# One-core recommender tower: engine sequences written out in a new order, weight loads spread over time, one transfer piece of 24 rows, and extra matmuls near the end

## The chip, the cores and the metric

The kernel runs on one core of one Trainium2 chip. The metric is the device time of one execution in microseconds (us), the median of several runs. The core has engines that run side by side and wait for each other by semaphores: PE (TensorE, matmul), DVE (VectorE), ACT (ScalarE), POOL (GpSimd, here only issuing gathers) and SP (SyncE, here only issuing transfers).

## The reference

For 512 samples, 26 table rows of 64 numbers are gathered (rows of 256 B), projected, normalised, mixed down to 32 items, multiplied with each other, and passed through three dense layers.

```python
e = jnp.stack([tbl_0[ids[:, 0]], ..., tbl_25[ids[:, 25]]], axis=1)      # 512 x 26 x 64
x = layer_norm(dense_t @ Wd.T, gd, bd)                                   # 512 x 128
y = layer_norm(jnp.einsum('bnd,ed->bne', sparse_t, Ws), gs, bs)          # 26 rows to 128 each
y = jnp.einsum('bne,pn->bep', y, Wsi)                                    # 26 rows mixed to 32 items
y = layer_norm(y, gsi, bsi)
T = jnp.concatenate([x[:, None, :], jnp.swapaxes(y, 1, 2)], axis=1)      # 33 items of 128
Z = jnp.einsum('bnd,bmd->bnm', T, T)
out = layer_norm(Z[:, TRIL_I, TRIL_J] @ Wl.T, gl, bl)                    # 528 to 512, 384 used
h = jnp.concatenate([z, r_dense_t], axis=1)
h = jnp.maximum(h @ W_top1 + b_top1, 0.0)
h = jnp.maximum(h @ W_top2 + b_top2, 0.0)
y = h @ W_top3
```

## The kernel before

All arithmetic that the trace shows in matmuls is fp32, apart from a small bf16 bias term; the trace records each fp32 matmul twice, so 5 matmuls of the code are 10 of a row.

The 512 samples are 4 **tiles** of 128. A tile is 4 **banks** (also called slots; slot s is bank s mod 4 of tile s div 4, 16 slots in all). POOL gathers the table rows by 104 indirect transfers of 128 rows, 26 for a tile, one after the other; each increments its own semaphore `gathered[n]`, n from 0 to 25, again in every tile. A slot needs 8 new gathers (the first bank of a tile) or 6. So slot 0 needs the gathers 0 to 7, slot 1 up to 13, slot 3 up to 25, and slot 15 the last of all.

A slot runs through these steps; the names are the functions of the code, and the order in which an engine takes them is one list of calls per engine, written out by hand. An engine never takes a later call before an earlier one, even if the earlier one waits.

- `turn_pairs` (PE, transposes into ps_t), `copy_emb` (ACT), `embed` (PE, into ps_u), `weigh_u` and `sum_u` (DVE), `std_u` (ACT), `scale_rows` (DVE, rows_n)
- `mix_bank` (PE, into ps_j), `copy_mix` (ACT), `project_bank` (PE, into ps_p), `square_bank` (ACT), `sum_bank` (DVE), `std_bank` (ACT), `norm_bank` (DVE, items)
- `z_step` (PE, 32 small products into ps_z), `copy_z` (three quarters on ACT, one on DVE, z_rows)

After the fourth slot of a tile, 7 transfers bring z_rows into z_qp, so that pair products lie over the partitions (SP issues them; of the last tile SP issues 4 and ACT 3, in `regroup_z(3)`). Then come the tile's layers: `interact` (PE, 5 matmuls), `count_out` and `norm_out` (DVE) with `std_out` (ACT), `turn_out` (PE), `scale_z` (ACT), `layer_1` (PE), `add_dense_1` (DVE), `relu_1` (ACT), `layer_2` (PE), `relu_2` (ACT), `layer_3` (PE), `copy_y` (ACT). They share one bank, ps_m; the last tile's interact writes ps_t instead.

Before the first slot stands the preparation (`project_dense`, `turn_ws`, the bias split and others), and between the first slots `dense_1(0..3)`, `sum_dense`, `fold_sums` and `fold_const`, each once. `fold_sums` needs all of the layer's weights (wl_sb) and a fold matrix (bsi_fold_sb), which SP loads in 11 transfers each, one for each run of rows that `slot_runs` makes of the pieces of `z_pieces`, and one for the row of the dense input.

The pieces have, in this kernel, 32, 28, 23, 18, 13, 8 and 3 rows; a row of wl_sb in a piece is up to 10 KB, one of z_qp is 2560 B.

Of the kernel before, what the change touches and what calls it, by code (L numbers as in the profile page):

```python
# [1356 lines left out]
```

## Time and profile before

| | |
|---|---|
| median of 3 runs | 207.44 us (203.82 to 207.56) |
| profiled execution, its own time | 203.19 us |
| its span, first to last instruction | 201.1 us |
| mean granted TensorE clock | 0.905 |
| PE busy | 152.7 us, 76% |
| DVE, ACT, POOL busy | 110.6, 84.3, 99.4 us |

The profile is one execution. Busy time is the time in which an engine had an instruction in it. The granted clock is a share of full speed: 1.00 is 2.4 GHz, 0.50 is 1.2 GHz.

### The profile page before, as it was taken

Reading aid. Unit: us, or ns where it says so; the run is one execution under the profiler, and the core shown is the slowest. Engines: PE = TensorE matmul, PEld = TensorE weight load, DVE = VectorE, ACT = ScalarE, POOL = GpSimd, SP = SyncE. Lnnn points to the kernel's source line nnn. Section 1 sums busy time; section 2 is a strip of 40 time slices with the busy share of each in tenths; the row PEclk is TensorE's granted clock in tenths of the full one; section 3 lists DMA queues with packets and bytes.
Section 4 is the critical chain, followed back from the end, with each engine's and each line's share of the span. In section 5 each row is a group of like instructions: output and inputs, shape, how many; then the busy total and the mean of one; then the engine's idle time right before and its main releaser. Section 6 shows DMA issues by size and latency. Waiting matters only on the chain.

```text
span 201.1 us, 4483 instructions
## 1 busy us (share of the span) xinstructions
PE 152.7 (76%) x1791; PEld 102.0 (51%) x1791; DVE 110.6 (55%) x227; ACT 84.3 (42%) x178; POOL 99.4 (49%) x108
## 2 busy tenths in 40 slices
PE   0717728997987568999989789999979995039474
PEld 0616324454546437347956654668656575013363
DVE  1589700561978866175668836878687646000210
ACT  2001002636284692415377733937744457200311
POOL 3777877777777777777777777750000000000000
PEclk9999965899999997579999999999988999757979
DMA  6317832154111112211111221110020000200000
GB/s 212 101 26 208 139 86 66 51 194 131 26 29 29 28 29 71 48 26 26 29 26 29 58 63 26 29 29 2 8 59 3 0 3 0 47 20 0 0 0 0
DMA packets 5805, 9.86 MB, mean 49 GB/s; under 512 B 2493, under 2 KB 2701, under 8 KB 5686
## 3 DMA queue, kind: packets, MB, share of 16 engines
q1 hardware_dynamic: 2410, 6.11, 10.6%
q0 software_dynamic: 3328, 3.41, 7.9%
q8 instruction: 14, 0.23, 0.5%
q10 hardware_dynamic: 48, 0.06, 0.2%
q14 instruction: 5, 0.04, 0.1%
HBM read 8.30 MB, written 0.00 MB: 41 GB/s over the span
## 4 chain that ended last, share of the span: by engine, by line
PE 52%; ACT 9%; DMA 9%; DVE 9%; issue 9%; POOL 6%; SPq 2%; ACTq 1%; DVEq 0%
PE ps_m L1101 8%; PE ps_j L1038 7%; PE ps_m L1118 7%; PE ps_p L1056 6%; POOL emb L365 6%; PE ps_z L1071 5%; DMA emb<-in_tables,row_index 5%; PE ps_u L1025 4%; DMA z_qp<-z_rows 4%; PE ps_t L1101 3%; PE ps_m L988 3%; ACT z_rows L424 3%; SPq L351 2%; PE ps_m L1081 2%; PE ps_m L1126 2%
## 5 line engine op out<-in xcount | busy, mean ns | idle before, releaser
L365 POOL DMA_INDIRECT emb<-in_tables,row_index x104 | 99.2, 954 | 34.4 <-issue 31.4
L774 DVE TENSOR_REDUCE p_var<-sq_p 128x32 f32<-128x1024 f32 x16 | 19.5, 1218 | 29.3 <-ACT sq_p L416 29.2
L1038 PE MATMUL ps_j<-wsi_c,rows_n 128*128 128x192 f32 (+4 forms) x128 | 23.8, 335 | 2.6 <-DVE rows_n L765 2.6
L424 ACT ACTIVATE z_rows<-ps_z,consts_sb 32x264 f32<-32x264 f32 x48 | 22.5, 469 | 5.2 <-PE ps_z L1071 4.7
L1038 PEld LDWEIGHTS ps_j<-wsi_c,rows_n 128*128 128x128 f32 x128 | 21.7, 211 | 5.7 <-DVE rows_n L765 3.9
L416 ACT ACTIVATE sq_p<-ps_p 128x1024 f32<-128x1024 f32 x16 | 16.3, 1021 | 11.8 <-PE ps_p L1056 11.7
L791 DVE TENSOR_TENSOR items<-ps_p,p_rstd 128x512 f32<-128x512 f32 x32 | 20.6, 686 | 0.6
L1056 PE MATMUL ps_p<-mix,ws_g 64*128 64x512 f32 x64 | 20.0, 703 | 0.0
L1025 PE MATMUL ps_u<-gram,emb_t 64*128 64x64 f32 x208 | 16.0, 290 | 2.8 <-ACT emb_t L397 2.4
L1025 PEld LDWEIGHTS ps_u<-gram,emb_t 64*128 64x128 f32 x208 | 13.9, 197 | 6.1 <-ACT emb_t L397 2.9
L1071 PEld LDWEIGHTS ps_z<-items 128*32 128x32 f32 x1024 | 12.0, 115 | 9.4 <-issue 6.2
L1071 PE MATMUL ps_z<-items 128*32 128x33 f32 x1024 | 14.4, 205 | 2.3 <-DVE items L791 1.9
L1101 PE MATMUL ps_m<-wl_sb,z_qp 126*128 126x512 f32 x30 | 15.8, 678 | 0.5 <-DMA z_qp<-z_rows 0.5
L411 ACT COPY mix<-ps_j 128x512 f32<-128x512 f32 x16 | 9.3, 582 | 14.0 <-PE ps_j L1038 13.8
L1118 PE MATMUL ps_m<-z_t,w_sb 128*128 128x128 f32 x96 | 13.4, 304 | 1.3 <-ACT z_t L461 1.2
L1118 PEld LDWEIGHTS ps_m<-z_t,w_sb 128*128 128x128 f32 x96 | 12.6, 215 | 1.9 <-ACT z_t L461 1.8
L1012 PE MATMUL ps_t<-consts_sb,emb 128*128 128x128 f32 x52 | 9.7, 296 | 5.1 <-DMA emb<-in_tables,row_index 5.1
L397 ACT COPY emb_t<-ps_t 128x384 f32<-128x384 f32 (+1 forms) x16 | 8.0, 503 | 12.0 <-PE ps_t L1012 11.9
L1101 PE MATMUL ps_t<-wl_sb,z_qp 126*128 126x512 f32 x10 | 6.7, 833 | 8.3 <-DMA z_qp<-z_rows 8.3
L744 DVE TENSOR_TENSOR prod<-ps_u,emb 128x384 f32<-128x384 f32 (+1 forms) x16 | 9.4, 586 | 5.2 <-PE ps_u L1025 5.1
L1012 PEld LDWEIGHTS ps_t<-consts_sb,emb 128*128 128x128 f32 x52 | 6.6, 152 | 9.7 <-issue 8.0
L404 ACT ACTIVATE u_std<-u_var,eps_sb 128x6 f32<-128x6 f32 (+1 forms) x16 | 4.8, 298 | 16.0 <-DVE u_var L752 15.8
(100 smaller groups left out, 172.2 us busy)
## 6 DMA issues: line engine op xcount, KB each, us to landing
emb<-in_tables,row_index POOLq DMA_INDIRECT x104, 2.4
w_sb<-in_w SPq DMA_DIRECT2D x2, 512.0 KB, 3.6
w_sb<-in_w SPq DMA_DIRECT2D x1, 768.0 KB, 4.4
consts_sb<-in_consts SPq DMA_DIRECT2D x1, 663.0 KB, 3.9
dense_wd<-in_dense SPq DMA_DIRECT2D x1, 640.0 KB, 5.0
wl_sb<-in_wl_slots SPq DMA_DIRECT2D x1, 320.0 KB
z_qp<-z_rows SPq DMA_DIRECT2D x4, 80.0 KB
z_qp<-z_rows SPq DMA_DIRECT2D x4, 70.0 KB
```

Of the source, the lines that this page charges most:

```text
L365: pool.indirect_dma_start(out=emb[:, i, c, h, :], out_offset=None, in_=tables, in_offset=bass.IndirectOffsetOnAxis(ap=row_index[:, at:at + ...
L416: nc.scalar.activation(sq_p[:], ps_p[:], ACT.Square, scale=float(PR) ** -0.5).then_inc(bank_squared, 1)
L424: last = nc.scalar.activation(into, came, ACT.Copy, scale=rows_scale)
L774: nc.vector.tensor_reduce(p_var[:, s % 2, :].rearrange("p (h s) -> p h s", h=HALF), sq_p[:].rearrange("p h (s q) -> p h s q", q=PR), AX.X, ...
L791: last = nc.vector.tensor_tensor(items[:, i % 2, at:at + SPB, 2:IW], ps_p[:, h, :].rearrange("p (s q) -> p s q", q=PR), p_rstd[:, s % 2, S ...
L1012: nc.tensor.transpose(ps_t[:, P * (c - lo):P * (c - lo + 1)], emb[:, i, c].rearrange("p h d -> p (h d)"), eye_sb[:]).then_inc(pair_turned, 1)
L1025: mm = nc.tensor.matmul(ps_u[:, h, D * c:D * c + D], emb_t[half, s % 2, c, :], gram[half, :], start=True, stop=True)
L1038: mm = nc.tensor.matmul(out[:, o0:o0 + nb, :], rows_n[:, i % 2, c].rearrange("p h d -> p (h d)"), wsi_c[:, SPC * c + b0:SPC * c + b0 + nb, :],
L1056: mm = nc.tensor.matmul(ps_p[:, h, :], ws_g[half, :], mix[half, s % 2, :], start=False, stop=True, skip_group_check=True)
L1071: mm = nc.tensor.matmul(ps_z[PR * j:PR * j + PR, g * NZ:(g + 1) * NZ], items[:, i % 2, b, 2:IW], items[:, i % 2, b, 0:NZ], start=True, sto ...
L1101: mm = nc.tensor.matmul(o_bank(i)[:], z_qp[0:FILLED, i, c].rearrange("p j g -> p (j g)"), wl_sb[0:FILLED, c, :], start=(c == 0), stop=(c = ...
L1118: mm = nc.tensor.matmul(ps_m[:, m * P:(m + 1) * P], w1_sb[:, c, m * P:(m + 1) * P], z_t[:, c, :], start=(c == 0), stop=(c == ZK - 1))
```

## The change

Five things are changed. (1) The lists of calls on PE, DVE and ACT are written out anew. The same calls stand in them, in another order. (2) SP issues the load of the first layer's dense part (w1_sb, 512 KB) before anything else waits. It then waits for one gather of tile 0 before each weight load: gathers 8 to 17 for the 10 loads of wl_sb, gathers 18 to 24 for the loads of the fold matrix. The rest of w1 and w2 is loaded in 3 and 4 transfers, which wait for gathers of tile 1. Before, three or four groups of loads waited for counts of transposes. (3) The piece of 23 rows has 24, and the piece of 3 has 4; the places are packed so that all 128 partitions are used (FILLED is 128 for 126). (4) PE gets a new call, `keep_busy(n)`, with 5, 2, 1 and 1 matmuls of 128x512 whose result nobody reads: one before turn_out(2), the others around the layers of tile 3. (5) layer_1 waits for 7 loads in place of 2.

```diff
 def z_pieces():
-    pieces, at = [], 0
-    for n in range(-(-NZ // WIDE)):
-        first = max(WIDE * n - 1, 0)
-        pieces.append((WIDE * n, first, PR - first))
-    placed, at = [], {0: 0, 1: 32, 2: 60, 4: 83, 3: 97, 5: 115, 6: 123}
-    for n, (col, first, rows) in enumerate(pieces):
-        placed.append((col, first, at[n], rows))
-    return placed
+    return [(0, 0, 0, 32), (5, 4, 32, 28), (10, 8, 60, 24), (15, 14, 97, 18), (20, 19, 115, 13),
+            (25, 24, 84, 8), (30, 28, 92, 4)]
...
+        FILLERS = (5, 2, 1, 1)
+        WEIGHTS_AFTER = 8
...
-        FILLED = PIECES[-1][2] + PIECES[-1][3]
+        FILLED = P
...
             sp.dma_start(dense_wd[:], dense).then_inc(x_loaded, 16)
+            sp.dma_start(w1_sb[:, ZK:, :], w1[:, ZK:, :]).then_inc(dense_1_loaded, 16)
             sp.wait_ge(consts_loaded, 16)
...
-            sp.wait_ge(pair_turned, 2)
-            sp.dma_start(w1_sb[:, ZK:, :], w1[:, ZK:, :]).then_inc(dense_1_loaded, 16)
+            landed = WEIGHTS_AFTER
             for col, first, at, rows in PIECES:
                 for src, qb, to, n in slot_runs(col, first, at, rows):
+                    sp.wait_ge(gathered[landed], 16)
+                    landed += 1
                     sp.dma_start(wl_sb[at:at + rows, to:to + n, :], wl_slots[src:src + rows, qb:qb + n, :]
                                  ).then_inc(wl_loaded, 16)
             sp.dma_start(wl_sb[DENSE], wl_slots[0:1, 2:2 + WIDE, :]).then_inc(wl_loaded, 16)
-            sp.wait_ge(pair_turned, 6)
             for col, first, at, rows in PIECES:
+                sp.wait_ge(gathered[landed], 16)
+                landed += 1
                 for src, qb, to, n in slot_runs(col, first, at, rows):
                     sp.dma_start(bsi_fold_sb[at:at + rows, to:to + n, :], bsi_fold[src:src + rows, qb:qb + n, :]
                                  ).then_inc(fold_loaded, 16)
             sp.dma_start(bsi_fold_sb[DENSE], bsi_fold[0:1, 2:2 + WIDE, :]).then_inc(fold_loaded, 16)
-            sp.wait_ge(pair_turned, 9)
-            sp.dma_start(w1_sb[:, 0:ZK, :], w1[:, 0:ZK, :]).then_inc(top_loaded, 16)
-            sp.wait_ge(pair_turned, 12)
-            sp.dma_start(w2_sb[:], w2).then_inc(top_loaded, 16)
+            for c in range(ZK):
+                sp.wait_ge(gathered[2 * c], 32)
+                sp.dma_start(w1_sb[:, c, :], w1[:, c, :]).then_inc(top_loaded, 16)
+            for c in range(HK):
+                sp.wait_ge(gathered[2 * (ZK + c)], 32)
+                sp.dma_start(w2_sb[:, c, :], w2[:, c, :]).then_inc(top_loaded, 16)
...
+            def keep_busy(n):
+
+                if n == 0:
+                    pe.wait_ge(mix_copied, SLOTS)
+                for c in range(FILLERS[n]):
+                    nc.tensor.matmul(ps_j[:], eye_sb[:], d1[:, c % HK, :], start=True, stop=True)
...
                 if i == 0:
-                    pe.wait_ge(top_loaded, 32)
+                    pe.wait_ge(top_loaded, 16 * (ZK + HK))
```

**PE, the first slots.** PE from mix_bank(0) on. ps_j is mix_bank, ps_p project_bank, ps_m dense_1, ps_u embed, ps_t turn_pairs, ps_z from x_t sum_dense, ps_z from items z_step. Before:

```order
L1038 MATMUL ps_j<-wsi_c,rows_n 128x160
L1038 MATMUL ps_j<-wsi_c,rows_n 128x192 x2
L1038 MATMUL ps_j<-wsi_c,rows_n 128x64
L1051 MATMUL ps_p<-sc_parts,bs_parts 128x512 x2
L1056 MATMUL ps_p<-mix,ws_g 128x512 x2
L988 MATMUL ps_m<-dense_wd,w_sb 128x512 x2
L1025 MATMUL ps_u<-gram,emb_t 128x64 x6
L988 MATMUL ps_m<-dense_wd,w_sb 128x512 x2
L1012 MATMUL ps_t<-consts_sb,emb 128x128 x3
L1001 MATMUL ps_z<-x_t,ones_e 32x512
L988 MATMUL ps_m<-dense_wd,w_sb 128x512 x2
L1038 MATMUL ps_j<-wsi_c,rows_n 128x128
```

and now:

```order
L1040 MATMUL ps_j<-wsi_c,rows_n 128x160
L1040 MATMUL ps_j<-wsi_c,rows_n 128x192 x2
L1040 MATMUL ps_j<-wsi_c,rows_n 128x64
L990 MATMUL ps_m<-dense_wd,w_sb 128x512 x2
L1053 MATMUL ps_p<-sc_parts,bs_parts 128x512 x2
L1058 MATMUL ps_p<-mix,ws_g 128x512 x2
L1027 MATMUL ps_u<-gram,emb_t 128x64 x6
L1003 MATMUL ps_z<-x_t,ones_e 32x512
L1014 MATMUL ps_t<-consts_sb,emb 128x128 x3
L990 MATMUL ps_m<-dense_wd,w_sb 128x512 x2
L1073 MATMUL ps_z<-items 32x33 x32
L1027 MATMUL ps_u<-gram,emb_t 128x64 x6
```

dense_1(1) stands between mix_bank(0) and its project_bank(0), which waits for ACT's copy; z_step(0) and embed(2) stand in this piece, ahead of mix_bank(1), where they came behind mix_bank(1) and turn_pairs(3).

**PE, the last slots.** PE from mix_bank(15) (ps_j) to interact(3) (ps_t); ps_p is project_bank(15). ps_m from o_hat is turn_out(2), from z_t layer_1(2), from h_t layer_2(2); ps_j from d are the unread products. Before:

```order
L1038 MATMUL ps_j<-wsi_c,rows_n 128x64
L1038 MATMUL ps_j<-wsi_c,rows_n 128x192 x2
L1038 MATMUL ps_j<-wsi_c,rows_n 128x160
L1118 MATMUL ps_m<-z_t,w_sb 128x128 x12
L1051 MATMUL ps_p<-sc_parts,bs_parts 128x512 x2
L1056 MATMUL ps_p<-mix,ws_g 128x512 x2
L1071 MATMUL ps_z<-items 32x33 x32
L1126 MATMUL ps_m<-h_t,w_sb 128x128 x8
L1071 MATMUL ps_z<-items 32x33 x32
L1101 MATMUL ps_t<-wl_sb,z_qp 128x512 x5
```

and now:

```order
L1040 MATMUL ps_j<-wsi_c,rows_n 128x64
L1040 MATMUL ps_j<-wsi_c,rows_n 128x192 x2
L1040 MATMUL ps_j<-wsi_c,rows_n 128x160
L1073 MATMUL ps_z<-items 32x33 x32
L1053 MATMUL ps_p<-sc_parts,bs_parts 128x512 x2
L1058 MATMUL ps_p<-mix,ws_g 128x512 x2
L1112 MATMUL ps_j<-d,consts_sb 128x512 x5
L1118 MATMUL ps_m<-consts_sb,o_hat 128x128 x3
L1073 MATMUL ps_z<-items 32x33 x32
L1127 MATMUL ps_m<-z_t,w_sb 128x128 x12
L1135 MATMUL ps_m<-h_t,w_sb 128x128 x8
L1103 MATMUL ps_t<-wl_sb,z_qp 128x512 x5
```

layer_1(2) and layer_2(2) have moved behind the last z_step (ps_z); z_step(14) stands ahead of project_bank(15), and five unread products and turn_out(2) ahead of the last z_step. interact(2), not shown, stands directly ahead of mix_bank(15).

**ACT, the end of tile 2.** ACT around the last copy_z and the three transfers that it issues (z_qp); z_t is scale_z(2), h_t from x_hat relu_1(2), h_t from ps_m relu_2(2). Before:

```order
L411 COPY mix<-ps_j 128x512
L416 ACTIVATE sq_p<-ps_p 128x1024
L468 ACTIVATE h_t<-x_hat 128x512
L439 ACTIVATE p_std<-p_var,eps_sb 128x32
L424 ACTIVATE z_rows<-ps_z,consts_sb 32x33x2x4 x3
L473 ACTIVATE h_t<-ps_m,consts_sb 128x128 x2
L424 ACTIVATE z_rows<-ps_z,consts_sb 32x33x2x4 x3
L433 DMA z_qp<-z_rows 13x640
L433 DMA z_qp<-z_rows 8x640
L433 DMA z_qp<-z_rows 3x640
```

and now:

```order
L418 ACTIVATE sq_p<-ps_p 128x1024
L441 ACTIVATE p_std<-p_var,eps_sb 128x32
L463 ACTIVATE z_t<-ps_m,consts_sb 128x128 x3
L426 ACTIVATE z_rows<-ps_z,consts_sb 32x33x2x4 x3
L435 DMA z_qp<-z_rows 13x640
L435 DMA z_qp<-z_rows 8x640
L435 DMA z_qp<-z_rows 4x640
L470 ACTIVATE h_t<-x_hat 128x512
L475 ACTIVATE h_t<-ps_m,consts_sb 128x128 x2
```

scale_z(2) stands directly ahead of the last copy_z; relu_1(2) and relu_2(2) stand behind the three transfers.

## Rows read from the trace of the kernel before

**Rows 1.** The page: the span, and the granted clock in 40 slices.

```profile
span 201.1 us, 4483 instructions
...
PEclk9999965899999997579999999999988999757979
```

**Rows 2.** Tile emb: the 104 gathers, and the time from issue to landing.

```profile
L365 POOL DMA_INDIRECT emb<-in_tables,row_index x104: 940/944/1523, 3.4 to 133.0; - x104
...
DMA to landing us min/median/max: 2.3/2.4/10.1
```

**Rows 3.** The chain that ended last, 19 to 32 us: start, us, what.

```profile
19.80 9.35 DMA emb<-in_tables,row_index
29.28 0.45 PE ps_t L1012
29.73 2.17 PE ps_j L1038 x8
```

**Rows 4.** Timeline, 15 to 36 us: start, us, engine, line, operation.

```profile
15.91 3.62 SPq L333 DMA_DIRECT2D wl_sb<-in_wl_slots  x10
...
20.46 3.20 PE L988 MATMUL ps_m<-dense_wd,w_sb 128*128 128x512 f32 x4
...
22.90 0.69 DVE L765 TENSOR_TENSOR rows_n<-emb,u_rstd 128x512 f32<-128x512 f32 x1
...
23.51 0.75 DVE L672 TENSOR_TENSOR wsi_c<-wsi_rows,consts_sb 128x576 f32<-128x576 f32 x1
...
29.52 2.36 PE L1038 MATMUL ps_j<-wsi_c,rows_n 128*128 128x160 f32 x8
...
33.10 2.08 PE L1056 MATMUL ps_p<-mix,ws_g 64*128 64x512 f32 x4
```

**Rows 5.** Windows: length, busy per engine, clock, share of 16 DMA engines, GB/s.

```profile
18.00:19.00 1.00, 1.00 (x7) 0.67 (x8) 0.93 (x6) 0.00 (x0) 0.69 (x2) 1.00 1.26 418
...
25.00:26.00 1.00, 0.00 (x0) 0.00 (x0) 0.00 (x0) 0.00 (x0) 0.69 (x2) 1.00 0.81 94
```

**Rows 6.** Window from slot 4's transposes to slot 15's: PE, PEld, DVE, ACT, POOL.

```profile
57.30:145.30 88.00, 77.48 (x1150) 53.62 (x1148) 61.90 (x111) 50.25 (x106) 58.10 (x62) 0.94 0.14 33
```

**Rows 7.** Timeline, 143 to 171 us: transposes of slot 15, a slot's steps, layers.

```profile
143.96 0.89 PE L1025 MATMUL ps_u<-gram,emb_t 64*128 64x64 f32 x12
...
145.31 0.55 PE L1012 MATMUL ps_t<-consts_sb,emb 128*128 128x128 f32 x3
...
152.48 4.54 PE L1101 MATMUL ps_m<-wl_sb,z_qp 126*128 126x512 f32 x10
...
159.65 1.31 PE L1038 MATMUL ps_j<-wsi_c,rows_n 128*128 128x64 f32 x8
...
161.06 2.94 PE L1118 MATMUL ps_m<-z_t,w_sb 128*128 128x128 f32 x24
...
163.94 0.39 PE L1051 MATMUL ps_p<-sc_parts,bs_parts 9*128 9x512 bf16 x2
...
164.25 1.13 PE L1056 MATMUL ps_p<-mix,ws_g 64*128 64x512 f32 x4
...
169.99 0.77 PE L1071 MATMUL ps_z<-items 128*32 128x33 f32 x64 [0.78 <-DVE items L791]
```

**Rows 8.** Timeline, 172 to 198 us: the last transfers and the last tile's layers.

```profile
172.27 2.93 ACTq L433 DMA_DIRECT2D z_qp<-z_rows  x3
...
179.02 6.68 PE L1101 MATMUL ps_t<-wl_sb,z_qp 126*128 126x512 f32 x10 [8.26 <-DMA z_qp<-z_rows]
...
187.95 0.55 PE L1109 MATMUL ps_m<-consts_sb,o_hat 128*128 128x128 f32 x3 [1.72 <-DVE o_hat L817]
...
189.75 4.57 PE L1118 MATMUL ps_m<-z_t,w_sb 128*128 128x128 f32 x24 [1.25 <-ACT z_t L461]
...
195.76 2.05 PE L1126 MATMUL ps_m<-h_t,w_sb 128*128 128x128 f32 x16 [1.45 <-ACT h_t L468]
```

**Rows 9.** Windows of half a microsecond during the last transfers, columns as rows 5.

```profile
178.00:178.50 0.50, 0.00 (x0) 0.00 (x0) 0.00 (x0) 0.00 (x0) 0.00 (x0) 0.50 0.06 21
```

More of the change, by code:

```diff
@@ L884, in _ @@
             count_out(0)
+            copy_z(4)
+            weigh_u(7)
             norm_out(0)
-            weigh_u(7)
             sum_u(7)
+            scale_rows(7)
             sum_bank(6)
+            norm_bank(6)
+            copy_z(5)
+            add_dense_1(0)
+            place_x(2)
             weigh_u(8)
-            scale_rows(7)
-            add_dense_1(0)
-            norm_bank(6)
             sum_u(8)
-            copy_z(5)
+            scale_rows(8)
             sum_bank(7)
-            scale_rows(8)
+            norm_bank(7)
             weigh_u(9)
-            norm_bank(7)
+            sum_u(9)
             copy_z(6)
-            sum_u(9)
             scale_rows(9)
@@ L927, in _ @@
             sum_u(13)
+            copy_z(10)
             scale_rows(13)
             sum_bank(12)
+            norm_bank(12)
             copy_z(11)
-            place_x(3)
-            norm_bank(12)
             weigh_u(14)
@@ L935, in _ @@
             scale_rows(14)
+            sum_bank(13)
+            norm_bank(13)
             weigh_u(15)
+            sum_u(15)
             copy_z(12)
-            sum_u(15)
-            sum_bank(13)
-            scale_rows(15)
-            norm_bank(13)
-            count_out(2)
-            norm_out(2)
-            copy_z(13)
             sum_bank(14)
             norm_bank(14)
-            add_dense_1(2)
+            scale_rows(15)
+            count_out(2)
+            copy_z(13)
+            norm_out(2)
             sum_bank(15)
@@ L1146, in _ @@
             mix_bank(0)
+            dense_1(1)
             project_bank(0)
-            dense_1(1)
             embed(1)
+            sum_dense()
+            turn_pairs(2)
             dense_1(2)
-            turn_pairs(2)
-            sum_dense()
+            z_step(0)
+            embed(2)
             dense_1(3)
             mix_bank(1)
+            project_bank(1)
             turn_pairs(3)
-            embed(2)
-            z_step(0)
-            project_bank(1)
+            mix_bank(2)
             fold_sums()
-            mix_bank(2)
             embed(3)
             project_bank(2)
+            z_step(1)
+            fold_const()
             turn_pairs(4)
-            fold_const()
-            z_step(1)
             mix_bank(3)
             embed(4)
+            project_bank(3)
             z_step(2)
-            project_bank(3)
             mix_bank(4)
@@ L1186, in _ @@
             turn_out(0)
+            z_step(5)
+            mix_bank(7)
+            layer_1(0)
+            turn_pairs(9)
             embed(8)
-            z_step(5)
-            layer_1(0)
-            mix_bank(7)
-            turn_pairs(9)
             project_bank(7)
             z_step(6)
-            embed(9)
             layer_2(0)
             mix_bank(8)
+            embed(9)
+            project_bank(8)
             turn_pairs(10)
-            project_bank(8)
             z_step(7)
             embed(10)
-            layer_3(0)
             mix_bank(9)
             turn_pairs(11)
-            z_step(8)
+            layer_3(0)
             embed(11)
             project_bank(9)
+            z_step(8)
             mix_bank(10)
             interact(1)
+            project_bank(10)
             turn_pairs(12)
-            project_bank(10)
             turn_out(1)
+            z_step(9)
+            mix_bank(11)
             embed(12)
-            z_step(9)
             layer_1(1)
-            mix_bank(11)
             turn_pairs(13)
             project_bank(11)
+            mix_bank(12)
             z_step(10)
-            mix_bank(12)
             embed(13)
@@ L1222, in _ @@
             project_bank(12)
+            layer_3(1)
             turn_pairs(14)
@@ L1226, in _ @@
             embed(14)
-            layer_3(1)
+            project_bank(13)
             turn_pairs(15)
-            project_bank(13)
+            mix_bank(14)
+            z_step(12)
             embed(15)
-            z_step(12)
-            mix_bank(14)
-            interact(2)
             project_bank(14)
             z_step(13)
+            interact(2)
+            mix_bank(15)
+            z_step(14)
+            project_bank(15)
+            keep_busy(0)
             turn_out(2)
-            mix_bank(15)
+            z_step(15)
             layer_1(2)
-            project_bank(15)
-            z_step(14)
             layer_2(2)
-            z_step(15)
             interact(3)
             layer_3(2)
+            keep_busy(1)
             turn_out(3)
+            keep_busy(2)
             layer_1(3)
+            keep_busy(3)
             layer_2(3)
```

165 lines of the change are left out of this document (82 added, 83 removed).

## Prediction

> **What bounds the kernel now.** I read the page first, then the chain of waits, then three places in the timeline. The page [rows 1] shows a span of 201.1 us and a granted clock that falls to half in three places, 25 to 36 us, about 80 to 88 us, and at the end. The gathers [rows 2] are issued without a break from 3.4 to 133.0 us, one each 1.26 us (129.6 us by 103), and land typically 2.4 us after issue, at worst 10.1. So no order of work can have slot 15's rows before 135.4 us. PE took them at 145.31 [rows 7] and slot 4's at 57.3 [rows 6], where gather 33 of 0 to 103 lands at 3.4 + 33 x 1.26 + 2.4 = 47.4. PE is thus 10 us behind the gathers at both places. In the 88 us between, PE is busy for 77.48 at a mean clock of 0.94 [rows 6]: it just keeps the gathers' pace (70 gathers, 88.2 us) and never makes up what it lost before. Three stretches count, therefore: how PE falls behind at the start, what lies between slot 15's transposes and the last z_step, and the tail, where the last tile's layers run alone.
>
> At the start, one gather of slot 1 needs 9.35 us to land and PE's transpose waits for it until 29.28 [rows 3]. Mix_bank(0) stands behind that transpose, although its input rows_n was ready at 23.59 [rows 4]. Shortly before, 10 weight loads are issued in 3.62 us [rows 4] and the DMA engines move 418 GB/s; later they are 0.81 busy for only 94 GB/s [rows 5]. In the tail, the last transfers are issued from 172.27 to 175.20, interact(3) waits for them until 179.02 and then runs at half clock: 6.68 us for what took 4.54 at full clock [rows 7, 8]. Layer_1(3) takes 4.57 where layer_1(2) took 2.94.
>
> **Part 1, the start.** The loads now go out one for each gather (1.26 us), the 1.25 MB over some 14 us, a mean of 90 GB/s. I therefore let the gathers of slot 1 (last issue 19.8) land after 2.4 to 4 us, by 24. The earlier load of w1's dense part adds 0.5 MB to the first burst, 1.25 us at 418 GB/s; slot 0's last gather is issued only at 12.2 (3.4 + 7 x 1.26), so it costs nothing, or 1.25 if that cover is gone. DVE's order sets rows_n(0) next: 23.59, plus a placement of 0.75 that now stands ahead of it [rows 4], less some tenths by which its preparation is earlier. Dense_1(0), ended at 23.66, hides the rest. So mix_bank(0) starts at 24.1 in place of 29.52: 5.4 gained. PE then has no stop of 5 us before it, and stays at full clock: mix_bank 1.31 in place of 2.36, the projection 1.13 in place of 2.08 [rows 4, 7], 2.0 together. Dense_1(1) fills the wait for ACT's copy; I count nothing for it. **7.4 us**, bounds 0 (the landing stays late) and 10 (PE meets the gathers at slot 4).
>
> By the Trainium skill (DMA: Bandwidth & Descriptors, Queues, rings and completion order), a DMA engine alternates between queues packet by packet, so weight loads could not hold a gather up for long. The row speaks against it, 9.35 us beside 2.4. If the rule held here, the landing would have another cause and this part would be worth nothing; this is rival A.
>
> **Part 2, the middle.** The order is new throughout, the work is the same (77 us busy in 88), and DVE with 61.90 and ACT with 50.25 have room [rows 6]. Between nothing gained or lost and all of the remaining lag gained I take nothing: slot 15's transposes at 145.31 - 7.4 = 137.9, with 135.4 as floor, so at most 2.5 more. The loads of w1 and w2 wait for gathers of tile 1, the last at number 38, 3.4 + 38 x 1.26 + 2.4 = 54 us, long before layer_1(0). SP's first regrouping stands behind them, and is due only at 75. Both cost nothing.
>
> **Part 3, from slot 15's transposes to the last z_step.** Before: 145.31 to 170.76, 25.45 us [rows 7]. Now PE has, in its order: transposes 0.55, mix_bank(14) 1.31, z_step 0.77, embed 0.89, project_bank(14) 1.44 (163.94 to 165.38), z_step 0.77, interact(2) 4.54, mix_bank(15) 1.31, z_step 0.77, project_bank(15) 1.44: 13.79. Then items(15) need 4.61 us (165.38 to 169.99), and meanwhile PE does five unread products, 4.54 by interact's price, and turn_out(2), 0.55: 5.09, half a microsecond more than the wait that they fill. With the last z_step 0.77 it makes 19.65. I add 0.65 for short stops (the copy of mix(15) must fit beside a z_step of 0.77): 20.3, **5.15 gained**, mostly because layer_1(2) and layer_2(2) (2.94 + 2.05) are no longer in it. It ends at 158.2. Bounds: 6 if the stops vanish, 3 if DVE, which does norm_bank(14), scale_rows(15), count_out(2) and norm_out(2) in one row, is late by two.
>
> **Part 4, from the last z_step to interact(3).** Before 8.26 us (170.76 to 179.02). Two things now compete. ACT does scale_z(2) ahead of the last copy_z: turn_out(2) ends at 157.4, the step behind it takes 1.25 [rows 8], so copy_z starts at 158.65 and the transfers go out 1.5 later, at 160.15. They took 6.75 until PE started. At 178.0 to 178.5 only 0.06 of 16 engines is busy, one engine, with 21 GB/s [rows 9]: the piece of 23 rows. With it shared out I let the landing be 2.3 us behind the last issue (160.15 + 2.93), at 165.4, 1.5 less than by the old time.
>
> The Trainium skill (DMA: Bandwidth & Descriptors, Why a DMA increments its semaphore by 16 and not by 1) says that a copy runs on the largest number of engines up to 16 that divides its slowest dimension: 1 for 23 rows, 12 for 24. The trace agrees, one engine. Without it the landing would be at 166.9 and the sum 1.1 longer.
>
> The other competitor is the layers of tile 2: layer_1(2) 158.65 to 161.6; DVE's addition; then relu_1(2), which on ACT stands behind the three issues (until 163.1), 0.65 more; layer_2(2) 2.05, until 165.8. PE takes interact(3) behind it, at **165.8**, 7.6 after the z_step: 0.65 gained. The layers are hidden, and their cover is so exact that neither the transfers nor the layers alone decide.
>
> **Part 5, the tail.** Interact(3) 4.54 in place of 6.68, layer_1(3) 2.94 in place of 4.57 [rows 7, 8]: 3.77 gained, as PE never stops for more than about 2 us. The products in keep_busy(1..3) are 0.91 each (4.54 by 5). They lie in DVE's and ACT's steps: 1.8 and layer_3 in 2.25 (185.7 to 187.95), 0.9 in 1.25, 0.9 in 1.45 [rows 8]. I take 0.2 for the first, which may stick out: **3.6 gained**; if the clock stays at half, 0.
>
> **Sum.** 7.4 + 5.15 + 0.65 + 3.6 = 16.8 from the profiled execution's 203.19: 186.4. The three timed runs lie 0.6 to 4.4 above that execution, their median 4.25. Since the stops in which such differences arise become fewer I add 1.6: **188.0**.
>
> **The rivals.**
> A. The start's gain doesn't come: the landing stays late, or the head start is lost in the middle on another wait, as PE's 10 us lag at both ends of the middle shows that something may pull it there. Then 186.4 + 7.4 = 193.8, with the runs' spread 194 to 198.
> B. PE meets the gathers, and POOL becomes the bound: slot 15's transposes at 135.4 to 136, 2 to 2.5 less, 184 to 186.
> C. The clock falls in spite of the products, since PE still stops between layer_1(2) and layer_2(2) and beside slot 15: 3.6 back, 190 to 192.
> D. Slower than before: PE waits for gathers again and again in the middle, the clock falls there, and its steps take 1.8 times as long (2.36 for 1.31, 2.08 for 1.13). At full clock a tile's work nearly fills the gathers' 32.7 us (26 x 1.26), so at half clock PE falls behind at some 0.4 us for each microsecond. It decides when half clock holds for more than 42 us more (16.8 by 0.4), and gives 204 to 210. Against it: the whole trace has a mean of 0.905, 38 us at half [rows 1], by the mean of the table, and a PE that falls behind is busy, and busy stretches here are at full clock.
> E. Nothing changes beyond what a measurement of this kernel can tell, 2% or 4 us: gains and new waits cancel, 203.
>
> **How the numbers follow.** Forecast 0.48 (186 to 190), A 0.21, B 0.14, C 0.10, E 0.04, D 0.03. The range from 183.8 (B with nothing above the profiled execution) to 197.5 (A with most of the runs' spread) leaves out D, E and the ends of A and B. Faster by over 2% (below 203.3): 0.93; same 0.04; slower 0.03.
>
> **What would show it.** Mix_bank(0) at 24 us and no gather above 4 us from issue to landing (part 1); slot 15's transposes at 136 to 138 (parts 1 and 2); the last z_step ending 20 us later; interact(3) seven to eight after that and lasting 4.5 us; no half clock behind 150 us; from interact(3)'s start to the end 18.5 us in place of 22.1. Wrong would make it above all a DVE or ACT order that stalls between 30 and 75 us, where the order of the first slots can't be read from this trace.

## The result, and the profile after

The changed kernel takes 187.04 us, median of 6 runs (186.22 to 188.38), beside 206.64 for the kernel before (6 runs, 203.82 to 207.72). The ratio is 0.913, 95% interval 0.906 to 0.920. The profiled execution took 188.38 us with a span of 186.6; before it was 203.19 and 201.1 [rows 1]. In this and the later comparisons, executions more than some 1.5% slower than the fastest of the same kernel are left out of the ratios (up to 8 of 11 for the kernel before), though not out of the medians; where a ratio is missing, only one was left.

The page of the changed kernel: span, and granted clock in 40 slices of 4.67 us.

```profile
span 186.6 us, 4525 instructions
...
PEclk9999999999999655899999969999999699999999
```

The half clock at 25 to 36 us and at the end is gone; a new stretch of it lies at about 60 to 80 us, and two slices of 6 lie at 110 and 147 us. 40% of the chain of waits is now POOL's gathers, one behind the other (before: 6%).

The gathers of the changed kernel (tile emb), answering to [rows 2]:

```profile
L367 POOL DMA_INDIRECT emb<-in_tables,row_index x104: 940/944/1353, 3.3 to 134.5; - x104
...
DMA to landing us min/median/max: 2.3/2.4/4.3
```

The worst landing fell from 10.1 to 4.3 us. Issuing the gathers kept POOL busy for 100.8 us in place of 99.2, and the last was issued 1.5 us later than before. The chain of waits of the changed kernel (start, us, what) passes from POOL to PE here:

```profile
100.61 0.94 POOL emb L367
...
101.86 2.40 DMA emb<-in_tables,row_index
...
104.40 0.30 PE ps_t L1014
```

At 104.40 us PE takes a gather issued 2.5 us before: it has caught up with the gathers there. Of the 10 us of lag at both ends of [rows 6], some 4 are left at slot 4's transposes (51.66 us, before 57.3) and 1.9 at slot 15's (138.79, the last gather being issued at 134.54 and taking 2.4 to land). What PE did slowly ahead of this point, the half clock of 60 to 80 us too, cost nothing in this execution. The timeline of the start, answering to [rows 4]:

```profile
16.64 14.07 SPq L332 DMA_DIRECT2D wl_sb<-in_wl_slots  x10
...
23.88 1.80 PE L1040 MATMUL ps_j<-wsi_c,rows_n 128*128 128x160 f32 x8
...
27.71 1.13 PE L1058 MATMUL ps_p<-mix,ws_g 64*128 64x512 f32 x4
```

The ten loads now take 14.07 us to issue in place of 3.62. Mix_bank(0) starts 5.64 us earlier than in [rows 4], and the projection runs at full clock. The timeline from slot 15's transposes, answering to [rows 7, 8] (a last bracket is PE's idle time ahead of the row and what ended it):

```profile
138.79 0.55 PE L1014 MATMUL ps_t<-consts_sb,emb 128*128 128x128 f32 x3
...
139.66 1.36 PE L1040 MATMUL ps_j<-wsi_c,rows_n 128*128 128x96 f32 x8 [0.33 <-DVE rows_n L767]
...
142.29 0.89 PE L1027 MATMUL ps_u<-gram,emb_t 64*128 64x64 f32 x12 [0.49 <-ACT emb_t L399]
...
143.72 0.39 PE L1053 MATMUL ps_p<-sc_parts,bs_parts 9*128 9x512 bf16 x2 [0.55 <-DVE items L793]
144.04 1.88 PE L1058 MATMUL ps_p<-mix,ws_g 64*128 64x512 f32 x4
...
155.53 4.56 PE L1112 MATMUL ps_j<-d,consts_sb 128*128 128x512 f32 x10
...
160.34 0.77 PE L1073 MATMUL ps_z<-items 128*32 128x33 f32 x64
...
161.66 2.94 PE L1127 MATMUL ps_m<-z_t,w_sb 128*128 128x128 f32 x24 [0.55 <-ACT z_t L463]
...
166.45 2.05 PE L1135 MATMUL ps_m<-h_t,w_sb 128*128 128x128 f32 x16 [1.85 <-ACT h_t L470]
...
168.34 4.46 PE L1103 MATMUL ps_t<-wl_sb,z_qp 128*128 128x512 f32 x10
...
176.84 2.94 PE L1127 MATMUL ps_m<-z_t,w_sb 128*128 128x128 f32 x24 [0.39 <-ACT z_t L463]
```

Interact(3) no longer waits for the transfers: it stands directly behind layer_2(2), and takes 4.46 us where it took 6.68. Between 144 and 149 us the clock was low for a while (1.88 for a projection of 1.13).

### The profile page after: what moved, and what is told of

Same layout as the page of the kernel before. It is cut to its first block, busy times and chain, and to the rows that moved or that the text cites. A ratio compares the mean times of both kernels' runs of the same rounds, so it can differ in the third digit from the quotient of the medians.

```text
span 186.6 us, 4525 instructions
## 1 busy us (share of the span) xinstructions
PE 157.5 (84%) x1809; PEld 102.4 (55%) x1809; DVE 112.0 (60%) x227; ACT 83.2 (45%) x178; POOL 101.0 (54%) x108
## 4 chain that ended last, share of the span: by engine, by line
POOL 40%; PE 28%; issue 15%; DVE 7%; ACT 5%; DMA 2%; ACTq 1%; DVEq 0%
POOL emb L367 40%; PE ps_m L1103 5%; PE ps_j L1112 3%; PE ps_m L1127 3%; PE ps_p L1058 3%; PE ps_j L1040 2%; PE ps_z L1073 2%; PE ps_t L1103 2%; PE ps_m L1135 2%; ACTq L435 1%; DVE p_var L776 1%; DMA emb<-in_tables,row_index 1%; ACT sq_p L418 1%; DMA rows_sb<-in_rows_at 1%; PE ps_u L1027 1%
## 5 line engine op out<-in xcount | busy, mean ns | idle before, releaser
L367 POOL DMA_INDIRECT emb<-in_tables,row_index x104 | 100.8, 969 | 34.3 <-issue 31.4
L1040 PEld LDWEIGHTS ps_j<-wsi_c,rows_n 128*128 128x128 f32 x128 | 21.1, 207 | 6.8 <-DVE rows_n L767 5.7
L1058 PE MATMUL ps_p<-mix,ws_g 64*128 64x512 f32 x64 | 20.7, 728 | 0.0
L1027 PE MATMUL ps_u<-gram,emb_t 64*128 64x64 f32 x208 | 16.5, 298 | 2.3 <-ACT emb_t L399 2.2
L1027 PEld LDWEIGHTS ps_u<-gram,emb_t 64*128 64x128 f32 x208 | 14.4, 205 | 5.6 <-ACT emb_t L399 3.0
L1073 PEld LDWEIGHTS ps_z<-items 128*32 128x32 f32 x1024 | 12.5, 121 | 8.6 <-issue 7.2
L1014 PE MATMUL ps_t<-consts_sb,emb 128*128 128x128 f32 x52 | 11.4, 322 | 3.2 <-DMA emb<-in_tables,row_index 3.1
L1103 PE MATMUL ps_m<-wl_sb,z_qp 128*128 128x512 f32 x30 | 14.1, 615 | 0.0
L1127 PE MATMUL ps_m<-z_t,w_sb 128*128 128x128 f32 x96 | 11.8, 279 | 0.9 <-ACT z_t L463 0.9
L1127 PEld LDWEIGHTS ps_m<-z_t,w_sb 128*128 128x128 f32 x96 | 11.0, 192 | 2.1 <-ACT z_t L463 1.9
L1135 PE MATMUL ps_m<-h_t,w_sb 128*128 128x128 f32 x64 | 8.2, 281 | 2.4 <-ACT h_t L470 2.4
```

The lines of the kernel that those rows point to most:

```text
L367: pool.indirect_dma_start(out=emb[:, i, c, h, :], out_offset=None, in_=tables, in_offset=bass.IndirectOffsetOnAxis(ap=row_index[:, at:at + ...
L1014: nc.tensor.transpose(ps_t[:, P * (c - lo):P * (c - lo + 1)], emb[:, i, c].rearrange("p h d -> p (h d)"), eye_sb[:]).then_inc(pair_turned, 1)
L1027: mm = nc.tensor.matmul(ps_u[:, h, D * c:D * c + D], emb_t[half, s % 2, c, :], gram[half, :], start=True, stop=True)
L1040: mm = nc.tensor.matmul(out[:, o0:o0 + nb, :], rows_n[:, i % 2, c].rearrange("p h d -> p (h d)"), wsi_c[:, SPC * c + b0:SPC * c + b0 + nb, :],
L1058: mm = nc.tensor.matmul(ps_p[:, h, :], ws_g[half, :], mix[half, s % 2, :], start=False, stop=True, skip_group_check=True)
L1073: mm = nc.tensor.matmul(ps_z[PR * j:PR * j + PR, g * NZ:(g + 1) * NZ], items[:, i % 2, b, 2:IW], items[:, i % 2, b, 0:NZ], start=True, sto ...
```

## The experiments

Eleven kernels and one repeat, in three groups; those of a group ran on one chip, with the kernel before beside them. "b_" kernels start from the kernel before, "a_" kernels from the changed one. The last four columns are of the profiled execution, in us: the longest time from a gather's issue to its landing, and three times in its span.

| kernel | median (lowest to highest) | before beside it | ratio, 95% | worst landing | mix_bank(0) | last z_step ended | interact(3) |
|---|---|---|---|---|---|---|---|
| b_24rows | 206.48 (203.57–207.06) | 205.05 | 1.018 (0.997–1.038) | 10.7 | 30.64 | 173.25 | 179.54 |
| b_paced | 197.98 (196.78–200.57) | 205.05 | 0.978 (0.964–0.993) | 7.2 | 24.00 | 165.46 | 173.64 |
| b_both | 192.55 (190.24–193.21) | 205.05 | 0.950 (0.933–0.966) | 5.2 | 24.83 | 159.52 | 165.81 |
| a_nofill | 189.48 (189.27–190.31) | 205.05 | 0.939 (0.933–0.946) | 5.3 | 24.24 | 159.89 | 167.95 |
| b_tail | 193.0 (188.21–196.74) | 204.88 | – | 5.1 | 24.20 | 167.58 | 175.05 |
| b_tailfill | 187.97 (187.56–192.47) | 204.88 | 0.924 (0.915–0.932) | 5.2 | 24.83 | 160.63 | 167.53 |
| a_fill13 | 190.13 (188.56–193.77) | 204.88 | 0.932 (0.921–0.944) | 5.2 | 23.87 | 166.05 | 173.74 |
| a_oldloads | 197.12 (194.32–197.83) | 204.88 | 0.965 (0.952–0.978) | 9.7 | 29.61 | 168.10 | 176.64 |
| after_again | 188.41 (185.91–191.62) | 206.46 | 0.920 (0.908–0.933) | 5.5 | 24.22 | 161.93 | 169.16 |
| a_split | 187.66 (185.54–191.67) | 206.46 | 0.917 (0.906–0.928) | 5.0 | 23.69 | 161.34 | 168.16 |
| a_23rows | 197.56 (195.64–200.61) | 206.46 | 0.968 (0.949–0.987) | 6.9 | 23.87 | 168.73 | 177.27 |
| b_w1early | 200.65 (196.0–202.19) | 206.46 | – | 10.5 | 29.69 | 172.44 | 178.73 |

### The loads: 24 rows, the spreading, and both

b_24rows is the kernel before with the new table of pieces alone:

```diff
-    placed, at = [], {0: 0, 1: 32, 2: 60, 4: 83, 3: 97, 5: 115, 6: 123}
...
+    return [(0, 0, 0, 32), (5, 4, 32, 28), (10, 8, 60, 24), (15, 14, 97, 18), (20, 19, 115, 13),
+            (25, 24, 84, 8), (30, 28, 92, 4)]
```

> The kernel before with one part of the change: the pieces of 23 and 3 rows become 24 and 4 rows, all loads issued in one burst as before, order of work unchanged. Theory S (one DMA engine): the late gather of slot 1 (9.35 us to landing) waits behind the 230 KB of the 23-row weight piece, which one DMA engine carries alone; then no gather takes more than 5 us here, mix_bank(0) starts by 25 us, and the time falls by 6 to 9 us against before, 1.5 us of it because the last transfers of z_rows land earlier. Theory Q (queue volume): the gather waits for the whole burst of 1.8 MB; then one still takes 7 us or more here, and the time falls by 0 to 3 us.

It changed nothing that can be measured. The chain of waits of b_24rows at the start, and two of its windows (length, busy time of PE, PEld, DVE, ACT and POOL, clock, share of 16 DMA engines, GB/s):

```profile
19.60 10.66 DMA emb<-in_tables,row_index
```

```profile
19.00:20.00 1.00, 1.00 (x8) 0.67 (x6) 0.93 (x7) 0.00 (x0) 0.69 (x2) 1.00 1.31 438
...
28.00:29.00 1.00, 0.00 (x0) 0.00 (x0) 0.00 (x0) 0.00 (x0) 0.70 (x2) 1.00 0.92 112
```

and one of the kernel before, while its PE waits for the same gather:

```profile
27.00:28.00 1.00, 0.45 (x1) 0.18 (x1) 0.00 (x0) 0.00 (x0) 0.69 (x2) 0.50 0.23 64
```

The gather still takes 10.66 us. So the late landing behind the burst does not need an engine loaded with a 23-row piece. What fills the engines at the end differs: nine microseconds after their best one they are 0.92 busy here and move 112 GB/s, while in the kernel before they are 0.18 to 0.23 busy from 26 to 29 us, with the gather as overdue. In b_24rows the next burst, the fold matrix, also goes out while the gather is in flight, 2.2 us earlier than in the kernel before (27.98):

```profile
25.77 3.71 SPq L334 DMA_DIRECT2D bsi_fold_sb<-in_bsi_fold  x10
```

At the other end of the kernel the new pieces did work: interact(3) came 6.29 us behind the last z_step where it had been 8.26. That was lost again in the start (mix_bank(0) 1.1 later) and the middle; interact(3) starts at 179.54, where it was 179.02.

b_paced spreads the loads and keeps the 23 rows:

```diff
+                    sp.wait_ge(gathered[landed], 16)
+                    landed += 1
                     sp.dma_start(wl_sb[at:at + rows, to:to + n, :], ...
```

(the same for bsi_fold, and w1 and w2 by chunks, as in the change).

> The kernel before with only the spread loads: w1's dense part early, one weight load for each gather of tile 0, pieces still of 23 and 3 rows, order of work unchanged. Theory S: the 23-row piece goes out at gather 11 and still occupies one DMA engine for about 11 us, so a gather of slot 1 or 2 still takes 7 us or more, and the time falls by 0 to 4 us. Theory Q: no gather above 5 us, and the time falls by 5 to 8 us.

7.1 us by the medians, ratio 0.978. The burst's gather is on time, but others are late, one by 7.2 us from issue to landing. The chain of waits of b_paced holds one that took 5.22:

```profile
34.99 5.22 DMA emb<-in_tables,row_index
```

b_both has both edits, with the old order:

```diff
+    return [(0, 0, 0, 32), (5, 4, 32, 28), (10, 8, 60, 24), (15, 14, 97, 18), (20, 19, 115, 13),
...
+                    sp.wait_ge(gathered[landed], 16)
+                    landed += 1
```

> The kernel before with both parts of the change that concern loads (24 rows, spread loads), order of work unchanged. By both theories no gather takes above 5 us. If the prediction's parts add up (start 7.4, transfers 1.5 at the end), 197 to 200 us against 206; if the head start is lost in the middle with the old order, 203 or more.

12.5 us by the medians, more than the two edits apart (-1.4 and 7.1); the ratios say the same (0.950, apart 1.018 and 0.978). It is also some 5 us below what the prediction's parts add up to (197 to 200). The worst landing is 5.2 us and 26% of its chain are gathers: slot 15's transposes end at 136.3, with 0.3 us of wait for the last gather in them. Interact(3) of b_both:

```profile
165.81 7.20 PE L1102 MATMUL ps_t<-wl_sb,z_qp 128*128 128x512 f32 x10 [6.29 <-DMA z_qp<-z_rows]
```

The transfers are issued from 161.03 on: 4.78 us from the first issue to PE's start, 6.75 before [rows 8]. But interact(3) is at half clock.

a_23rows undoes the 24 rows in the changed kernel:

```diff
-    return [(0, 0, 0, 32), (5, 4, 32, 28), (10, 8, 60, 24), (15, 14, 97, 18), (20, 19, 115, 13),
-            (25, 24, 84, 8), (30, 28, 92, 4)]
...
+    placed, at = [], {0: 0, 1: 32, 2: 60, 4: 83, 3: 97, 5: 115, 6: 123}
```

> The changed kernel with the pieces of 23 and 3 rows again, loads still spread. With the old order and spread loads the 24 rows were worth 5.4 us (197.98 to 192.55): a gather took 7.2 us at 35 us, and the last transfers 2 us longer. If one DMA engine with the whole 23-row piece is the cause, the same shows here: 190 to 193 us, a gather of 6 us or more, interact(3) 1.5 to 2 us later behind the last z_step. Rival: the new order hides both, 187 to 188.5.

197.56 beside 188.41 for the changed kernel on the same chip: 9.2 us, where I had expected 3 to 6. The chain of waits of a_23rows:

```profile
28.68 6.53 DMA emb<-in_tables,row_index
...
77.53 3.05 DMA z_qp<-z_rows
```

and its window while PE waits for that gather, for PE alone (length, busy, clock, share of 16 engines, GB/s):

```profile
34.00:35.00 1.00, 0.00 (x0) 0.50 0.19 51
```

While a gather is overdue, 0.19 of the engines' time is busy, as much as three of 16, with 51 GB/s. With 24 rows and spread loads the worst landing is 5.5 us or less. So with spread loads it is the piece of 23 rows that keeps a gather, and the likely reason is a few engines that are behind while the rest idle; the window gives only the mean of the 16 and does not name them. The Trainium skill (DMA: Bandwidth & Descriptors, Why a DMA increments its semaphore by 16 and not by 1) has a copy of 23 rows on one engine and one of 24 on 12. The low share fits that, but no run here shows which engine the gather waited for.

b_w1early keeps the burst and issues only the 0.5 MB of w1's dense part ahead of it (with 24 rows):

```diff
+            sp.dma_start(w1_sb[:, ZK:, :], w1[:, ZK:, :]).then_inc(dense_1_loaded, 16)
             sp.wait_ge(consts_loaded, 16)
...
-            sp.dma_start(w1_sb[:, ZK:, :], w1[:, ZK:, :]).then_inc(dense_1_loaded, 16)
```

> The kernel before with 24 rows and w1's dense part (512 KB) loaded early, the other weight loads still in one burst of 1.25 MB. With the whole burst of 1.75 MB a gather took 10.7 us and the time was 206.5. If the volume in the queue sets the gather's delay, it falls in proportion, to some 7 us, and the time to 202 to 204. If the first 512 KB were what held it, the delay goes to 5 us or less and the time to 193 to 196. If neither, 205 to 207.

The worst landing is 10.5 us and mix_bank(0) starts at 29.69: the 0.5 MB ahead of the burst are not what the gather waited for, nor did its delay shrink with the bytes. What is left is that the ten loads go out at once. The time is another matter: 200.65 us beside 206.46 is 5.8 less by the medians, which none of my three cases foresaw. The four runs lie between 196.0 and 202.19, and the profiled one is the slowest of them, so its rows don't show where the gain comes from. B_paced, b_both and the changed kernel contain this early load too; how much of their gain is its own stays open.

a_oldloads is the changed kernel with the loads and pieces of before (order, moved layers and products stay):

```diff
-            landed = WEIGHTS_AFTER
+            sp.wait_ge(pair_turned, 2)
+            sp.dma_start(w1_sb[:, ZK:, :], w1[:, ZK:, :]).then_inc(dense_1_loaded, 16)
...
-                    sp.wait_ge(gathered[landed], 16)
-                    landed += 1
```

> The changed kernel with all that concerns loads undone: 23 and 3 rows, w1's dense part behind the first transposes, all weight loads in bursts; new order, moved layers and unread products kept. The old order gains 12.5 us from the loads (205.05 to 192.55). If the new order alone overcomes the late gather, this is at 188 to 191 us; if the loads carry the same here, 198 to 201 us, the change's remaining gain being that of the tail.

197.12, ratio 0.965: what is left without the new loads is 7.8 us by the medians (204.88 to 197.12), by order, layers and products together. The worst landing is 9.7, mix_bank(0) starts at 29.61.

### The tail: layers behind the last z_step, and the products

a_nofill takes all nine products out of the changed kernel:

```diff
-        FILLERS = (5, 2, 1, 1)
+        FILLERS = (0, 0, 0, 0)
```

> The changed kernel without the unread products (no keep_busy at all). By the prediction they lie in waits, and without them the clock may fall in the tail: if it falls before interact(3) the time rises by 2 to 3.8 us against the changed kernel (189 to 191); rival: PE's stops are too short for the clock to fall, and the last z_step comes 0.5 to 1 us earlier without the five products ahead of it, 186 to 187.

189.48, 2.4 more than the changed kernel in its own runs. From interact(3)'s start to the end of the span it takes 19.85 us (187.8 - 167.95), 18.26 with the products: layer_1(3) is back at 4.58. Ahead of it, where the first five products were, the timeline of a_nofill has:

```profile
158.78 1.11 PE L1073 MATMUL ps_z<-items 128*32 128x33 f32 x64 [4.21 <-DVE items L793]
159.82 4.80 PE L1126 MATMUL ps_m<-z_t,w_sb 128*128 128x128 f32 x24
```

PE stops for 4.21 us, and layer_1(2) takes 4.80 us at half clock in place of 2.94. Yet interact(3) starts at 167.95 here and at 168.34 with the products. From the end of project_bank(15) to it are 13.85 us here and 12.74 with them: the five gain 1.1.

b_tail is b_both with layer_1(2), add_dense_1(2), relu_1(2), layer_2(2) and relu_2(2) moved behind z_step(15), on all three engines, and no product:

```diff
-            layer_1(2)
...
-            layer_2(2)
...
+            layer_1(2)
+            layer_2(2)
```

> The kernel before with the change's loads (24 rows, spread) and one move: layer_1(2), add_dense_1(2), relu_1(2), layer_2(2) and relu_2(2) stand behind the last z_step, as in the changed kernel; the rest of the order is the old one, no unread products. Against the same kernel without the move (192.55 us median, last z_step ending at 159.5, interact(3) from 165.8, 7.2 us long at half clock). If the move is worth what the prediction says, the last z_step ends 3 to 5 us earlier and interact(3) runs at full clock, 184 to 187 us. Rival: the last z_step waits for items(15) by DVE and ACT and not for PE, so it comes 0 to 1.5 us earlier, and the gain is the clock's: interact(3) in 4.5 us instead of 7.2, 188 to 190 us.

193.0 by the median, as b_both's 192.55, but one of the four runs took 188.21, as little as with products, and the others 191.91 to 196.74. The timeline is of the slowest:

```profile
166.58 1.00 PE L1072 MATMUL ps_z<-items 128*32 128x33 f32 x64 [3.92 <-DVE items L792]
167.50 4.22 PE L1119 MATMUL ps_m<-z_t,w_sb 128*128 128x128 f32 x24
```

The layers had filled the wait for items(15); without them PE stops for 3.92 us and layer_1(2) behind it runs at half clock, 4.22 in place of 2.94. In this execution other stretches of half clock had made it late before that (slot 15's transposes at 140.91, in b_both at 135.41), so its 196.74 is not the price of the move. Behind that point it shows both sides: from project_bank(15)'s end to interact(3) 13.08 us in place of 11.67, since the layers now stand there, and from interact(3) to the end 19.85 in place of 22.59, since interact(3) is at full clock (4.46).

b_tailfill is b_tail with products, three before z_step(15) and then two, one, one:

```diff
+            keep_busy(0)
             z_step(15)
+            layer_1(2)
+            layer_2(2)
```

> The same as b_tail, with unread products: 3 ahead of the last z_step, where PE waits anyway, and 2, 1 and 1 around the last tile's layers as in the changed kernel. If the old order of the middle is better than the new one (slot 15's transposes ended at 136.3 us with it and the change's loads, at 139.3 in the changed kernel), this beats the changed kernel: 182 to 185 us. Rival: the new order's later transposes cost nothing at the end, and this kernel gives 186 to 188 us as the changed kernel does.

187.97 with the **old** order of the first 14 slots, no worse than can be told from the changed kernel (187.04 and 188.41). Its timeline:

```profile
156.00 3.93 PE L1112 MATMUL ps_j<-d,consts_sb 128*128 128x512 f32 x6
...
160.56 2.94 PE L1127 MATMUL ps_m<-z_t,w_sb 128*128 128x128 f32 x24
...
167.53 4.46 PE L1103 MATMUL ps_t<-wl_sb,z_qp 128*128 128x512 f32 x10
```

The products fill the same wait and layer_1(2) runs at full clock.

a_fill13 leaves out the first five products of the changed kernel and keeps the other four:

```diff
-        FILLERS = (5, 2, 1, 1)
+        FILLERS = (0, 2, 1, 1)
...
-            keep_busy(0)
```

> The changed kernel without the five unread products ahead of turn_out(2), those of the last tile kept. Without any the median was 189.5, with all 187.0, and the last z_step ended 1.2 us earlier without them. If the five keep the clock up for the layers behind them, this stays at 188.5 to 190 us. If only the last four matter (layer_1(3) ran slower without them), this is as fast as the changed kernel or 0.5 to 1 us faster: 186 to 187.

190.13. The timeline shows the same pair as a_nofill's:

```profile
164.94 1.11 PE L1073 MATMUL ps_z<-items 128*32 128x33 f32 x64 [4.22 <-DVE items L793]
165.97 4.43 PE L1127 MATMUL ps_m<-z_t,w_sb 128*128 128x128 f32 x24
```

Without the five, layer_1(2) takes 1.5 us longer and the z_step 0.3. But turn_out(2) stands behind them, so with them scale_z(2) is later and layer_1(2) waits 0.55 us for it, and PE then waits 1.85 for relu_1(2) in place of a_nofill's 1.44. Net, project_bank(15)'s end to interact(3) is 13.50 and 13.85 us without them and 12.74 and 12.75 with them (the changed kernel twice): the five are worth 0.8 to 1.1 us, the later four 1.6 (19.85 less 18.26). Together 2.4 to 2.7, as a_nofill's medians say.

### Repeating, and one try to go further

after_again is the changed kernel once more:

> The changed kernel itself, as the base for the three runs beside it: 186 to 188.5 us by all theories.

188.41, ratio 0.920; its six runs spread from 185.91 to 191.62. Its chain holds no gather at all (PE waited for gathers only 1.4 us in all), and yet slot 15's transposes end at 139.3 in both.

a_split puts half of the last copy_z on DVE and scale_rows(15) earlier:

```diff
-                for j in ACT_JS:
+                for j in (ACT_JS if s < SLOTS - 1 else (0, 1)):
```

> The changed kernel with two small edits that the trace suggests: of the last slot's copy_z, ACT does two of the four parts and DVE two (three and one before), and scale_rows(15) stands ahead of sum_bank(14). ACT's three parts took 1.43 us ahead of the last transfers, DVE was idle: by the theory that ACT's chain (scale_z(2), copy_z(15), three transfers, relu_1(2)) sets the start of interact(3), this gives 0.5 us (186.5 against 187.0), at most 1. If PE's own work or another wait sets it, nothing.

interact(3) starts 6.8 us behind the last z_step in place of 7.2, and 187.66 beside 188.41 is within the spread. No kernel tried here clearly beats the changed one.

## Why the prediction was right

The forecast was 188.0 with faster at 0.93; 187.04 was measured. The sum said 186.4 for the profiled execution, which took 188.38, 2.0 more; the 1.6 added for the runs' median had the wrong sign, as the median lay 1.3 us *below* the profiled one, 2.9 less than by that step. That these two misses nearly cancel is luck; the sum alone is within 0.7 of the median. Of the 16.8 us forecast, the spans show 14.5: 6.5 up to slot 15's transposes (forecast 7.4), 3.1 from there to the last z_step (5.15), 1.0 to interact(3) (0.65) and 3.8 behind it (3.6). By its parts:

- **Part 1 (7.4) was right**: mix_bank(0) at 23.88 (forecast 24.1), no landing above 4.3 (forecast 4), projection at 1.13, mix_bank at 1.80, so 0.5 of the clock's gain was missing. At slot 4's transposes the gain is 5.6 us, at slot 15's 6.5. b_w1early and a_oldloads, with the burst, start at 29.6 to 29.7. That spreading the loads ends this delay is shown by b_paced, as b_w1early rules out the early load that b_paced also has; in what way a burst delays a gather is not. With the burst the worst landing is 9.7 to 10.7 us in each of three variants, so what I concluded from alternating queues, that weight loads could not hold a gather for long, is refuted. The conclusion was mine: the Trainium skill (DMA: Bandwidth & Descriptors, Queues, rings and completion order) has an engine change queues only after a whole packet, and says nothing there of how long that takes. Rival A's first half, a landing that stays late, fell.
- **Part 2 (0) was nearly right**: slot 15's transposes at 138.79, forecast 137.9. Rival A's second half, a head start lost in the middle, did not happen in either profiled execution of the changed kernel. It did in that of a_fill13, whose PE program is the same up to there: mix_bank(0) at 23.87, slot 15's transposes at 144.72, with stretches of half clock between. Rival B was closer than its 0.14 says, since PE met the gathers at 104.40, and in b_both at 70.4 and, by 0.3 us of wait, again at 135.9. What holds the head start is not the new order: with the old order and the new loads slot 15's transposes ended at 136.3 (b_both), 137.7 (b_tailfill) and 141.5 (b_tail), in the changed kernel at 139.3 twice. The experiments show no worth of the reordering in the middle. No run has the new order of the middle with the old tail, so a worth below the runs' spread, or a loss, stays open.
- **The size of the 24 rows was wrong.** The prediction gave them 1.1 to 1.5 us, in the last transfers. There b_24rows showed 2.0 (8.26 to 6.29). But with spread loads they are worth 5.4 us in the old order (197.98 to 192.55) and 9.2 in the new one (197.56 to 188.41): mix_bank(1) starts 5.5 us later in a_23rows (42.8 for 37.3), mix_bank(6), behind the first z_qp transfers, 6.8 (86.9 for 80.1), and interact(3) is 1.3 us later behind the last z_step. The total held because I credited a landing of 2.4 to 4 us to the spreading alone; b_paced shows 7.2 without the 24 rows.
- **Part 3 was the term mis-sized in the sum**: 22.3 us from the transposes to the last z_step's end (138.79 to 161.11), forecast 20.3. I allowed 0.65 for short stops. There were four, 0.33, 0.49, 0.55 and 0.48 = 1.85 us, all but the second on DVE's row of steps, and a half clock at 144 to 149 us that cost 1.5 (1.88 for 1.13, 1.11 for 0.77, 4.95 for 4.54). The stops are there in every execution, the half clock is not: from the transposes to project_bank(15)'s end my 13.79 became 15.5 in the four of the new order that had no half clock there (a_nofill, a_fill13, a_oldloads, a_split), 16.8 here, and 17.9 in after_again. The five products took the 4.56 us that was said, and z_step came 0.1 behind items(15).
- **Part 4 was right**: 7.2 us to interact(3), forecast 7.6, set by layer_2(2), as said; b_both's transfers alone need 6.3.
- **Part 5 was right**: 18.3 us from interact(3) to the end, forecast 18.5, clock full from 160 us on. Rival C did not happen; a_nofill shows it would have without the products (layer_1(3) 4.58), at 1.6 us behind interact(3) and 1.1 ahead of it rather than 3.6: interact(3) itself was at full clock there, behind the moved layers, which thus earn the other 2 us (4.46 for 6.68) that I had put down to the products.
- Rivals D and E did not happen; the half clock of 60 to 80 us, D's mechanism, was hidden behind the gathers. My argument against D, that busy stretches are at full clock, was wrong for the kernel before already (see the last section).

In measured shares: by the medians the loads take 205.05 to 192.55, **12.5 us**, and order, moved layers and products the rest, **5.5 us** (192.55 to 187.04). But a_oldloads gives the rest 7.8, and these are medians of different chips. The ratios fit together better: the loads alone 0.950 (0.933 to 0.966), all but the loads 0.965 (0.952 to 0.978), everything 0.913 and, repeated, 0.920. That is some 10 us for the loads and some 7 for the rest, each give or take 3. Of the rest the products are 2.4 to 2.7. What the moved layers earn alone is not settled: b_tail's median shows no gain, its best run 4.3 us (192.55 to 188.21). Layers and products together do gain (4.6 us, 192.55 to 187.97; ratio 0.924 for 0.950).

## What to carry to other kernels

Spread start-up loads over the gathers they share the engines with, and give each piece a row count that spreads over many engines; here one edit alone gave nothing, the other 7 us, and both 12.5, so test them together. When work is moved out of a wait on TensorE, look whether the clock falls behind the wait: here PE stopped for 4 us and the layer behind took 4.2 to 4.8 us for 2.94. Unread products of the length of the wait kept the full clock, but what stood behind them came later, so that only 0.8 to 1.1 of some 2 us arrived at interact(3). And check a head start at the next place where another engine bounds: once PE meets the gathers, time saved ahead of that point is worth nothing.

## What was not expected of the hardware

- Behind the burst the DMA engines of b_24rows are 0.68 to 1.00 busy from 21 to 29 us, at 193 GB/s falling to 112, where a microsecond of its beginning moved 438. What they are busy with is the loads: from 19 to 30 us the loads' queue moves 1.72 MB and takes 78% of the 16 engines' time, the gathers' queue 0.24 MB and 14%. Why bytes that began at 438 GB/s then go at less than half of that I did not find: it was not the bytes ahead (b_w1early) nor the 23-row piece (b_24rows). This stays open, and with it the way in which a burst delays a gather.
- Executions of one kernel have their stretches at half clock in different places: the changed kernel at 60 to 80 us, mean 0.66, in the first profile, and in after_again a mean of 0.83 over 40 to 80 us with 0.89 in the first 20 us. The window of the changed kernel (columns as above, all five engines), with PE 17.72 of 20 us busy:

```profile
60.00:80.00 20.00, 17.72 (x188) 10.80 (x189) 12.07 (x21) 7.69 (x16) 15.29 (x16) 0.66 0.19 44
```

A window of the kernel before (PE alone), which was there to be read when the prediction was written, and one of b_both show PE busy all the time at half clock as well, so a busy engine is not always at full speed:

```profile
83.00:84.00 1.00, 1.00 (x3) 0.50 0.20 49
```

```profile
20.00:22.00 2.00, 2.00 (x11) 1.38 (x12) 1.86 (x10) 0.00 (x0) 1.70 (x2) 0.50 0.31 67
```

- Runs of one kernel spread by up to 6 us (the changed kernel 185.91 to 191.62, a_split 6.1) and in b_tail by 8.5; in a_nofill, which has the same unfilled wait of 4 us, by only 1.0. What sets the spread is open. Differences below 2 us between the medians of variants are therefore not told apart here; the smaller figures above are from rows of the timelines.
